# A graph network's edge-weight matrix built from two fp32r parts in a ring of six tile pairs instead of three bf16 parts

### What does this kernel compute?

```python
edge_index = jnp.stack([src, dst])
for layer in (L0_diffusion, L1_attention, L2_sage):     # shown in short
    h = jnp.maximum(_layernorm(x, axis=-1), 0.0)
    x = x + layer(h, edge_index, ...)
h = jnp.maximum(_layernorm(x, axis=-1), 0.0)

def L3(x, vals, weight, row, col):                      # vals = edge_weight, row = src, col = dst
    msgs = x[col] * vals[:, None]
    agg = jax.ops.segment_sum(msgs, row, num_segments=n)
    return jnp.einsum('nd,od->no', agg, weight)
x = x + L3(h, edge_weight, L3_weight, src, dst)
```

### What does the change do?

The edge weights are split into two fp32r parts. GpSimd copies the target one-hots to fp32r, ScalarE scales the source one-hots by the high part and VectorE by the low part. All three write into rings of six pairs. A tile then takes four matmuls. Pair g (from 6 on) may be written once pair g - 6 has been through TensorE, which is what `pair_pe` counts.

```diff
+            def targets(a, b):                       # GpSimd
+                for g in range(a, b):
+                    if g >= RING:
+                        pool.wait_ge(S["pair_pe"], g - RING + 1)
+                    nc.gpsimd.tensor_copy(to_dst[:, g % RING], dst_hot[:, g].rearrange("p n i -> p i n")).then_inc(S["dst_ok"], 1)
+            pool.wait_ge(S["hot_ok"], 2 * len(CHUNKS))
+            targets(0, RING)
             low_weights(ws_s, "ws_hi", "ws_lo", KT)
+            targets(RING, RING + 5)
             pool.wait_ge(S["mat_hi"], 1)
...
+            targets(RING + 5, PAIRS)                 # behind the low part of w_l
...
-            def low_tiles(a, b):                     # ScalarE
+            def high_sources(a, b):
                 for g in range(a, b):
+                    if g >= RING:
+                        act.wait_ge(S["pair_pe"], g - RING + 1)
                     for i in range(2):
-                        last = nc.scalar.activation(src_w[2][:, g, :, i], src_hot[:, g, :, i], ACT.Copy,
-                                                    scale=ew_lo32[:, 2 * g + i:2 * g + i + 1])
+                        last = nc.scalar.activation(from_src[0][:, g % RING, i], src_hot[:, g, :, i], ACT.Copy,
+                                                    scale=ew_part[0][:, 2 * g + i:2 * g + i + 1].bitcast(F32))
+                    last.then_inc(S["srchi_ok"], 1)
...
-            low_tiles(6, 12)
...
+            high_sources(6, 7)                       # between h1T_hi and tuT
...
                 exponentials(h)
+                if h in (1, 3, 6):
+                    high_sources(7 + h // 2 - h // 6, 8 + h // 2 - h // 6)
...
+            high_sources(10, 11)                     # behind the loop over heads
...
-            low_tiles(12, PAIRS)
+            high_sources(11, PAIRS)
...
-            def middle_part(a, b):                   # VectorE, also high_part(c)
+            def low_sources(a, b):
+                for g in range(a, b):
+                    if g >= RING:
+                        dve.wait_ge(S["pair_pe"], g - RING + 1)
+                    for i in range(2):
+                        last = nc.vector.tensor_scalar(from_src[1][:, g % RING, i], src_hot[:, g, :, i],
+                                                       ew_part[1][:, 2 * g + i:2 * g + i + 1].bitcast(F32), None, ALU.mult)
+                    last.then_inc(S["srclo_ok"], 1)
...
-            middle_part(0, 4)
-            middle_part(4, 8)
+            low_sources(0, RING)
...
-            high_part(0)                             # between hwb and poly2
-            high_part(1)                             # ahead of mask
-            middle_part(8, 12)
+            low_sources(6, 8)                        # ahead of tuT_lo
...
                 sources_first(h)
-                if h == 5:
-                    high_part(2)
+                if h in (3, 4, 5):
+                    low_sources(5 + h, 6 + h)
...
-            middle_part(12, PAIRS)
-            high_part(3)
+            low_sources(11, PAIRS)                   # behind agg2_lo
...
             def weigh_edges(a, b):                   # TensorE
                 for e in range(a, b):
+                    g, i = e // 2, e % 2
+                    if i == 0 or e == a:
+                        pe.wait_ge(S["dst_ok"], g + 1)
+                        pe.wait_ge(S["srchi_ok"], g + 1)
+                        pe.wait_ge(S["srclo_ok"], g + 1)
                     for half in range(NT):
-                        for part in range(3):
-                            last = nc.tensor.matmul(..., dst_hot[:, e // 2, half * P:(half + 1) * P, e % 2], src_w[part][:, e // 2, :, e % 2], ...)
+                        for part in range(2):
+                            last = nc.tensor.matmul(..., to_dst[:, g % RING, i, half * P:(half + 1) * P], from_src[part][:, g % RING, i], ...)
+                    if i:
+                        last.then_inc(S["pair_pe"], 1)
...
             aggregate_T(2, (0, 1), "agg2_pe")
+            weigh_edges(19, 22)
...
-            weigh_edges(19, 23)
+            weigh_edges(22, 26)
...
-            weigh_edges(23, ET)
+            weigh_edges(26, ET)
```

More of the change, by code:

```diff
@@ L44, in gnn_program @@
     CHUNKS = [(0, 1), (1, 4), (4, 8), (8, 12), (12, 15), (15, PAIRS)]
-    WEIGHED = [(0, 4), (4, 8), (8, 12), (12, PAIRS)]
+    RING = 6
     HALF = H // 2
@@ L86, in gnn_program @@
         ew = sb("ew", [P, ET])
-        ew_rest = sb("ew_rest", [P, ET])
-        ew_part = sb("ew_part", [P, 2, ET], BF16)
-        ew_lo32 = sb("ew_lo32", [P, ET])
+        ew_part = [sb(f"ew_{part}", [P, ET], F32R) for part in ("high", "low")]
         node_id = sb("node_id", [P, N, 2], BF16)
@@ L92, in gnn_program @@
         dst_hot = sb("dst_hot", [P, PAIRS, N, 2], BF16)
-        src_w = [src_hot] + [sb(f"src_w{i}", [P, PAIRS, N, 2], BF16) for i in (1, 2)]
+        to_dst = sb("to_dst", [P, RING, 2, N], F32R)
+        from_src = [sb(f"from_src_{part}", [P, RING, 2, N], F32R) for part in ("high", "low")]
         xs = [sb(f"x{i}", [P, NT, D]) for i in range(2)]
@@ L193, in gnn_program @@
                      "ld_cols", "ld_a", "ld_wsT", "node1_ok", "node_ids", "eye_ok", "eye_w_ok", "x2_beta", "pick_ok",
-                     "zero_ok", "ew_ok", "hot_ok", "srcw0_ok", "counted", "srcw1_ok", "srcw2_ok",
+                     "zero_ok", "ew_hi", "ew_lo", "hot_ok", "counted", "dst_ok", "srchi_ok", "srclo_ok", "pair_pe",
                      "counts_pe", "cnt_act", "cntT_pe", "cntT_ok", "sym_ok", "dinv_ok", "rsum_ok", "y2s_ok", "poly0_ok",
@@ L203, in gnn_program @@
                      "h2T_hi", "h2T_lo", "agg2_pe", "agg2_hi", "agg2_lo", "wl_hi", "wl_lo", "l2_pe", "relu_ok", "bn_ok",
-                     "bnsd_ok", "y_ok", "yT_pe", "weighed_pe", "mat_hi", "mat_lo", "h_hi0", "h_hi1", "h_lo", "agg3_pe",
+                     "bnsd_ok", "y_ok", "yT_pe", "mat_hi", "mat_lo", "h_hi0", "h_hi1", "h_lo", "agg3_pe",
                      "agg3_hi", "agg3_lo", "l3_pe", "x_ok", "warm_ok", "stored", "dve_own", "pool_own"):
@@ L296, in split_h @@
                 nc.scalar.copy(h_part[0][:, 0, :], hs[layer][:, 0, :]).then_inc(S["h_hi0"], 1)
-            def low_tiles(a, b):
+            def high_sources(a, b):
                 for g in range(a, b):
+                    if g >= RING:
+                        act.wait_ge(S["pair_pe"], g - RING + 1)
                     for i in range(2):
-                        last = nc.scalar.activation(src_w[2][:, g, :, i], src_hot[:, g, :, i], ACT.Copy,
-                                                    scale=ew_lo32[:, 2 * g + i:2 * g + i + 1])
-                    if (g + 1) in [end for _, end in WEIGHED]:
-                        last.then_inc(S["srcw2_ok"], 1)
+                        last = nc.scalar.activation(from_src[0][:, g % RING, i], src_hot[:, g, :, i], ACT.Copy,
+                                                    scale=ew_part[0][:, 2 * g + i:2 * g + i + 1].bitcast(F32))
+                    last.then_inc(S["srchi_ok"], 1)
             for t in range(NT):
@@ L326, in _ @@
                                      scale=rs[:, 0, t:t + 1]).then_inc(S[name], 1)
-            act.wait_ge(S["ew_ok"], 1)
+            act.wait_ge(S["ew_hi"], 1)
             for j in range(2):
@@ L331, in _ @@
             act.wait_ge(S["hot_ok"], 8)
-            low_tiles(0, 3)
+            high_sources(0, 3)
             act.wait_ge(S["counts_pe"], 1)
@@ L339, in _ @@
             act.wait_ge(S["hot_ok"], 2 * len(CHUNKS))
-            low_tiles(3, 6)
+            high_sources(3, 6)
             act.wait_ge(S["ld_ws"], 16)
@@ L428, in _ @@
             split_h(3)
-            act.wait_ge(S["weighed_pe"], 1)
+            act.wait_ge(S["pair_pe"], PAIRS)
             nc.scalar.copy(mat_part[0][:], halves(2)).then_inc(S["mat_hi"], 1)
@@ L478, in one_hot @@
                                         node_id[:].unsqueeze(1).broadcast_to([P, b - a, N, 2]), ALU.is_equal).then_inc(S["hot_ok"], 1)
-            def middle_part(a, b):
[L482 to L495, removed]
+            def low_sources(a, b):
[6 more added lines that the diff above has]
+                    last.then_inc(S["srclo_ok"], 1)
             nc.vector.memset(zeros[:], 0.0).then_inc(S["zeros_ok"], 1)
@@ L510, in _ @@
                     dve.wait_ge(S["ld_ew"], 16)
[L511 to L514, removed]
+                    nc.vector.tensor_copy(ew_part[0][:], ew[:]).then_inc(S["ew_hi"], 1)
+                    dve.wait_ge(S["ew_hi"], 1)
+                    nc.vector.tensor_tensor(ew_part[1][:], ew[:], ew_part[0][:].bitcast(F32), ALU.subtract).then_inc(S["ew_lo"], 1)
                 if c == 2:
@@ L520, in _ @@
                                                 ).then_inc(S["ln0_nmr"], 1)
-            middle_part(0, 4)
-            middle_part(4, 8)
+            dve.wait_ge(S["ew_lo"], 1)
+            low_sources(0, RING)
             dve.wait_ge(S["counts_pe"], NT)
@@ L778, in weigh_edges @@
                 for e in range(a, b):
```

(14 more changed lines are left out.)

### What did one profiled run look like?

One profiled execution on the slowest core, in us unless ns is written; L12 is line 12 of the kernel. 1 busy time (PEld: TensorE's weight loads), 2 busy tenths in 40 slices (PEclk: granted clock), 3 DMA queues, 4 the chain that ended last, 5 costly groups with the idle time before them and its releaser, 6 DMA issues.

```text
span 110.9 us, 1967 instructions
## 1 busy us (share of the span) xinstructions
PE 102.9 (93%) x729; PEld 82.9 (75%) x729; DVE 80.0 (72%) x201; ACT 66.6 (60%) x144; POOL 27.2 (25%) x26
## 2 busy tenths in 40 slices
PE   5969799989999999999799999999999999989990
PEld 2336585547449996777799998889999988869890
DVE  2899993698999363997968698994563859953241
ACT  4764068999928831499999605778934576422200
POOL 2000000049700000000044940179940019800000
PEclk9999999999999999999999999999999999999999
DMA  2999999500064000000000000000000000000014
GB/s 70 286 368 372 361 381 386 208 4 3 0 199 182 0 0 6 0 0 0 0 0 0 6 0 0 0 0 6 0 3 0 6 0 0 0 0 0 0 49 146
DMA packets 5001, 8.43 MB, mean 76 GB/s; under 512 B 1152, under 2 KB 1408, under 8 KB 4992
## 3 DMA queue, kind: packets, MB, share of 16 engines
q1 hardware_dynamic: 4704, 7.79, 20.2%
q10 hardware_dynamic: 288, 0.52, 1.3%
HBM read 7.79 MB, written 0.52 MB: 75 GB/s over the span
## 4 chain that ended last, share of the span: by engine, by line
PE 60%; DVE 25%; ACT 8%; issue 3%; DMA 2%; ACTq 0%; DVEq 0%
PE bank L785 15%; PE bank L851 5%; PE bank L990 5%; PE bank L998 5%; PE bank L1023 5%; PE bank L768 4%; PE bank L889 3%; DVE dst_hot L477 3%; DVE src_hot L477 3%; ACT w_l L366 3%; PE bank L817 3%; PE bank L958 3%; ACT w_l L374 2%; PE bank L806 2%; DVE h_low L471 2%
## 5 line engine op out<-in xcount | busy, mean ns | idle before, releaser
L246 POOL TENSOR_TENSOR w_low<-w_l,w_high 128x512 fp32r<-128x512 f32 x12 | 16.3, 1355 | 34.1 <-ACT w_high L343 22.4
L785 PE MATMUL bank<-src_w,dst_hot 128*128 128x256 bf16 x136 | 23.7, 275 | 0.0
L785 PE MATMUL bank<-src_hot,dst_hot 128*128 128x256 bf16 x68 | 18.7, 275 | 0.0
L302 ACT ACTIVATE src_w<-src_hot,ew_lo 128x256 bf16<-128x256 bf16 x34 | 15.1, 564 | 0.0
L785 PEld LDWEIGHTS bank<-src_w,dst_hot 128*128 128x128 bf16 x136 | 13.1, 96 | 2.2
L768 PE MATMUL bank<-dst_hot,src_hot 128*128 128x256 bf16 x68 | 9.1, 283 | 2.0 <-DVE src_hot L477 1.9
L768 PEld LDWEIGHTS bank<-dst_hot,src_hot 128*128 128x128 bf16 x68 | 6.4, 99 | 6.0 <-DVE src_hot L477 4.4
L366 ACT ACTIVATE w_l<-prod,tu 128x256 f32<-128x256 f32 x16 | 7.1, 495 | 2.1 <-DVE zmax L618 2.1
L251 POOL TENSOR_TENSOR mat_low<-cnt_mean,mat_high 128x512 fp32r<-128x512 f32 x1 | 1.3, 1283 | 27.0 <-ACT mat_high L399 27.0
L958 PE MATMUL bank<-wx,probs 128*128 128x65 f32 x64 | 7.8, 270 | 0.0
L785 PEld LDWEIGHTS bank<-src_hot,dst_hot 128*128 128x128 bf16 x68 | 7.0, 102 | 1.1
(11 more groups left out here) (188 smaller groups left out, 239.2 us busy)
## 6 DMA issues: line engine op xcount, KB each, us to landing
w_l<-in_w SPq DMA_DIRECT2D x1, 1024.0 KB, 8.2
w_l<-in_ws SPq DMA_DIRECT2D x1, 1024.0 KB, 12.0
probs<-in_ws_T SPq DMA_DIRECT2D x1, 1024.0 KB, 12.5
w_l2l<-in_wl_T SPq DMA_DIRECT2D x1, 1024.0 KB, 11.5
w_l<-in_w_T SPq DMA_DIRECT2D x1, 1024.0 KB, 13.4
w_l<-in_wr_T SPq DMA_DIRECT2D x1, 1024.0 KB, 5.3
rows_s<-in_rows SPq DMA_DIRECT2D x1, 794.0 KB, 9.7
x<-in_x ACTq DMA_DIRECT2D x2, 256.0 KB, 3.1
```

The lines of the kernel that those rows point to most:

```text
L246: nc.gpsimd.tensor_tensor(w_part[1][:, k], raw[:, k], w_part[0][:, k].bitcast(F32), ALU.subtract).then_inc(S[low_ok], 1)
L302: last = nc.scalar.activation(src_w[2][:, g, :, i], src_hot[:, g, :, i], ACT.Copy, scale=ew_lo32[:, 2 * g + i:2 * g + i + 1])
L785: last = nc.tensor.matmul(halves(2)[:, half, :], dst_hot[:, e // 2, half * P:(half + 1) * P, e % 2], src_w[part][:, e // 2, :, e % 2], sta ...
```

### How long did it take before?

| | before |
|---|---|
| median of 3 runs | 113.16 us (113.11 to 114.82) |
| profiled execution | 112.71 us, span 110.9 us |
| TensorE (PE) busy | 102.9 us, 93% |
| VectorE (DVE) busy | 80.0 us, 72% |
| ScalarE (ACT) busy | 66.6 us, 60% |
| GpSimd (POOL) busy | 27.2 us, 25% |
| granted TensorE clock | full in all 40 slices of the span |
| chain that ended last | PE 60%, DVE 25%, ACT 8%, issue 3%, DMA 2% |

### What happened to the run time?

New time over old: 1.103, so slower.

The kernel after takes 124.5 us (124.16 to 125.69, four runs) beside 113.13 us before: 1.103 times the time before, interval 1.100 to 1.106, outside the range and further than forecast. The profiled span grew from 110.9 to 122.4 us. (The bank of the weight matrix is used whole, two halves of 256 columns; "half-used" in the description of the kernel before was wrong.)

A forecast was written before the change was run, and what follows sets the result against it. TensorE was taken to bound most of the span, with only part of its saving on the path; -1.3 - 2.5 + 1.4 + 2.6 + 2.3 + 2 + 1 = +5.5 us, some overlap taken off, gave 118.0 us, range 114.8 to 121.3.

The forecast's parts named there:

- VectorE beside GpSimd ahead of the mixing: Early stage, ahead of the counts: GpSimd copies the first six pairs while VectorE scales, slowing VectorE; about 2 us lost.
- fewer matmuls ahead of the scores: Before the attention scores: five cheaper tiles save 1 us, the weight product VectorE no longer makes 0.3 us.
- ScalarE's pairs and waits, to the last transposes: Attention: pair 8 waits for tile 5 behind the fourth exponential; with three pairs at 0.9 us, last transposes 2.3 us later.
- VectorE's wait for the slot of pair 10: End of attention: VectorE waits 0.84 + 0.48 us for tile 9, then makes pair and product; 2.6 us on the path.
- VectorE beside GpSimd in the norm: Later, in the norm: VectorE slows beside GpSimd; 1 us lost.
- three tiles moved behind the aggregation: Behind the aggregation of layer two: three tiles moved there give back 1.4 us of the gain.
- shorter last block: Last weight block: shrinks until layer three's norm bounds it instead; about 2.5 us saved.
- ScalarE's term: Attention: ScalarE's three pairs at 0.9 us and its wait for pair 8's slot put the last transposes 2.3 us later.
- VectorE's term: End of attention: wait for pair 10's slot, the pair at 0.6 us and one more product at 0.6 us; 2.6 us.
- The early term: Ahead of the counts: VectorE scales the first six pairs beside GpSimd's copies; about 2 us lost.
- The tail's gain: Last weight block: about 2.5 us saved, until layer three's norm bounds the block.
- later contention in the norm: In the norm: VectorE slowed beside GpSimd; 1 us lost.

### Why was the prediction wrong?

It said slower, 118 us (114.8 to 121.3), from a sum of +5.5 us; the kernel came out 11.4 us slower. The direction and the mechanisms were right, and four of the sizes were too small or too hopeful. The step that failed most is ScalarE's wait for a ring slot in the attention: it was seen and got no price of its own, nor did the lower TensorE clock behind it, and the term came to +4.8 us where +2.3 was summed. The terms, and what the marks of the chains gave:

| term | predicted, us | measured, us |
|---|---|---|
| VectorE beside GpSimd ahead of the mixing | +2.0 | +2.7 |
| fewer matmuls ahead of the scores | -1.3 | -0.8 |
| ScalarE's pairs and waits, to the last transposes | +2.3 | +4.8 |
| VectorE's wait for the slot of pair 10 | +2.6 | +4.0 |
| VectorE beside GpSimd in the norm | +1.0 | -0.1 |
| three tiles moved behind the aggregation | +1.4 | +1.4 |
| shorter last block | -2.5 | -0.6 |
| sum | +5.5 | +11.5 |

Each measured figure is the difference between two marks and holds all that lies between them. The first is net of a stage that begins 0.7 us earlier in the kernel after, and of the weight product that VectorE no longer makes there (0.3 us of the predicted -1.3); counted from ScalarE's first scaling, the mixing came 3.4 us later.

**The main cause of the slowdown is the wait for ring slots inside engine programs that run strictly in order, together with the lower clock that TensorE had behind the waits.** With seven slots instead of six and every instruction at its place, the kernel took 117.86 us instead of 124.5, VectorE's output stage began at 65.55 us instead of 73.21, and the clock stayed full in the attention. With six slots and zero matmuls in TensorE's two gaps the kernel took 121.59 us; 1.6 us of that gain lies in the attention and is the clock's part. The second cause is GpSimd at work beside VectorE ahead of the mixing: with GpSimd's first copies moved behind its weight work alone, the kernel took 120.54 us. Seven slots and the moved copies together gave 113.83 us, so they explain 10.7 of about 11.4 us.

**ScalarE's term was sized at half, for want of one round trip and of the clock.** ScalarE must scale pair 8 behind the fourth exponential, and its slot is freed by a tile that stands behind that exponential's own transposes in TensorE's program. The prediction saw that wait, and gave it no price: three pairs at 0.9 us are 2.7 us already, and it put down 2.3 for all. ScalarE in fact stood idle 2.29 us there. In the marks the first pair costs 0.8 us (the lag behind the kernel before grows from 1.88 to 2.68 us), the round trip for pair 8 with its scaling 2.6 us (to 5.29), and the stretch to the last transposes 1.4 us more (to 6.70). That last part is the clock. TensorE was busy 2.0 of 4.6 us while ScalarE waited; in the 5.5 us after it the granted clock averaged 0.69 of 2.4 GHz, a mix of its 1.2 and 2.4 GHz levels. With ten zero matmuls in the gap the clock stayed full and the same heads took 3.85 us. The prediction did not speak of the clock at all, since the kernel before has it full everywhere; but the waits that it forecast were idle time for TensorE. The Trainium skill ("TensorE: Matmul & The Clock Gate", "What's actually happening") says that the slow clock is the default and that activity releases it; the trace agrees: the granted clock was 1.00 through the gap, 0.69 behind it, and 1.00 behind the gap filled with zeros.

**VectorE's term was right in kind, and its scaled pair was mis-sized.** VectorE had to write pair 10 ahead of the last two products of the attention, into a slot that came free one attend and one tile behind the last transposes. That wait measured 0.84 + 0.55 us, against 0.84 + 0.48 predicted, and the extra product 0.6 as predicted. The pair took 2.06 us where 0.6 was estimated. The slot comes free for VectorE and GpSimd at the same instant: VectorE scaled from 69.95 us, and GpSimd copied the targets from 69.98 and went on with a low part at 70.55. The prediction knew that VectorE slows beside GpSimd, and priced the pair as if VectorE were alone: with seven slots VectorE scaled the pair before it with GpSimd idle, in 0.60 us, and pair 10 again beside GpSimd, in 2.08. No run took GpSimd's work away from pair 10 itself.

**The early term hid a collision.** Beside GpSimd's copies VectorE's twelve scalings for the first six pairs took 5.35 us (3.23 with the copies moved), which the prediction had in mind. It missed that VectorE's delay, 1.1 us against ScalarE's first scaling, pushes the first polynomial of the diffusion layer under GpSimd's low parts of the attention weights, which had started just behind it before: 2.92 us instead of 0.88, and 0.88 again with the copies moved. The Trainium skill ("SBUF — State Buffer", "Who interferes with whom") describes a port pair shared by VectorE and GpSimd as an exclusive lock, held for the whole instruction. The trace agrees: the polynomial, with both inputs in SBUF, took 2.92 us, while the next one, with an input in PSUM, took 0.88 us beside GpSimd's low parts both in the kernel before (at 25.49 us) and with GpSimd's first copies moved (at 25.22 us).

**The tail's gain was mostly given back.** The last weight block did shrink below the norm that bounds it, as predicted. But TensorE then idled for the norm: it was busy 1.03 of the 3.3 us ahead of 110 us, and the last aggregation's 20 matmuls took 4.10 us, against 2.77 in the run with zero matmuls there. That is 1.3 of the 1.9 us by which the gain fell short of the predicted 2.5; the rest was not traced. What was filler before had also kept the clock up.

The 1.0 us for later contention in the norm did not come in this kernel: from output stage to norm it and the kernel before need the same time, 11.07 and 11.13 us. With seven slots 0.6 us of it did come (11.74 us, and 11.75 with the copies moved too). The gain ahead of the scores was 0.8 us, as the five tiles lay on the path there.

What no run settled is the last 0.9 us between 113.83 us, with both edits, and the 112.96 us of before measured beside it. By the marks of that run the output stage starts 0.5 us earlier than before, the stretch to the norm's end takes 0.6 us more, the three moved tiles 1.4 us more, and the last block gives back only 0.5 us. The last aggregation still ran at the lower clock (4.15 us, against 2.77 with zeros); zeros on top of both edits were not tried.

### What carries over to other kernels?

When buffers made once become a ring, follow each reuse through all programs: which instruction frees the slot, and what must happen before that instruction; if the freeing one stands behind something that the waiting engine has yet to produce or release, one slot more can be worth more than the matmuls saved bring on the path (6.6 us here, beside 0.8 us ahead of the scores and 0.6 us in the tail). Price the waits of TensorE twice, once as time and once as the clock behind them, and ask of every filler that is taken away whether it kept the clock up. When one semaphore releases two engines of which one is slowed by the other, as VectorE was by GpSimd, they meet just when it matters: price the released work at the slowed time.

### What did the runs show of the hardware?

- The granted clock, full in the whole kernel before, fell behind three stretches in which TensorE idled (busy 2.0 of 4.6 us, 0.28 of 2.2 us, and 1.03 of 3.3 us); 20 matmuls of 128x256 fp32r took 4.10 us behind the third, and 2.77 us with zeros in the gap.
- Even an instruction on 128x2 elements took longer beside GpSimd: the scaling of the row sums took 1.23 us at 25.75 us in the kernel after, and 0.23 us in the kernel before, where GpSimd had not yet begun.
- GpSimd's cast of 128x512 elements from bf16 to fp32r took 0.61 us (at 69.98 us in the kernel after), half of its subtraction of the same size right behind it (1.31 us).
